# One block for two feed-forward layers and a displacement, with new positions in the scan

**Trace summary.** How to read it: one execution, slowest core, us unless ns; L and a number is a source line. 1 busy time by engine, 2 the same in 40 slices (tenths; PEclk the granted TensorE clock), 3 DMA queues, 4 the chain that set the end, 5 groups by cost and what they waited for, 6 DMA issues and landing times. The chain is left out here.

```text
span 4084.6 us, 46958 instructions
## 1 busy us (share of the span) xinstructions
PE 3228.0 (79%) x12680; PEld 2031.4 (50%) x12680; DVE 3592.1 (88%) x3923; ACT 2425.7 (59%) x4146; POOL 2657.4 (65%) x2125
## 2 busy tenths in 40 slices
PE   5877778787877778787877768787679997958998
PEld 2444444444444444444444444444447774536776
DVE  4999999999999999999999999999947876856786
ACT  4756575576657556665756665675536553646653
POOL 3888988979798888879888897889901100441110
PEclk7888878797888879797878879787689998979999
DMA  3020221202020220202021120202030113451112
GB/s 136 9 106 19 88 73 36 91 17 99 9 106 31 77 81 27 92 17 98 17 99 47 61 92 16 91 17 98 1 101 31 48 63 109 166 189 61 47 48 79
DMA packets 82123, 275.22 MB, mean 67 GB/s; under 512 B 15116, under 2 KB 23820, under 8 KB 65444
## 3 DMA queue, kind: packets, MB, share of 16 engines
q1 hardware_dynamic: 80916, 270.75, 18.3%
q10 hardware_dynamic: 912, 1.10, 0.1%
HBM read 229.88 MB, written 41.95 MB: 67 GB/s over the span
## 5 line engine op out<-in xcount | busy, mean ns | idle before, releaser
L644 POOL TENSOR_TENSOR slot<-dtu,b_rep 128x512 f32<-128x512 f32 x1536 | 1909.7, 1272 | 338.7 <-PE ysum L350 337.5
L350 PE MATMUL ysum<-ident,slot 128*128 128x128 f32 x6144 | 1035.8, 316 | 537.2 <-POOL slot L654 281.9
L535 ACT ACTIVATE state<-dt,aneg 128x512 f32<-128x512 f32 x1536 | 1040.8, 688 | 484.0 <-DVE slot L735 457.0
L350 PEld LDWEIGHTS ysum<-ident,slot 128*128 128x128 f32 x6144 | 821.3, 162 | 985.7 <-POOL slot L654 372.3
L735 DVE TENSOR_TENSOR slot<-state,c_rep 128x512 f32<-128x512 f32 x1248 | 835.8, 670 | 0.0
L727 DVE TENSOR_TENSOR_SCAN state<-state,carry,slot 128x512 f32<-128x512 f32 x624 | 792.6, 1277 | 23.3 <-issue 10.2
L727 DVE TENSOR_TENSOR_SCAN state<-state,slot 128x512 f32<-128x512 f32 x624 | 756.3, 1219 | 50.6 <-ACT state L535 27.0
L654 POOL TENSOR_TENSOR slot<-slot,c_rep 128x512 f32<-128x512 f32 x288 | 365.4, 1269 | 79.8 <-ACT carry L544 47.6
L1092 ACT ACTIVATE hid_f<-ph_f,bias_f 128x512 f32<-128x512 f32 x240 | 164.7, 691 | 198.8 <-PE ph_f L967 197.4
L544 ACT ACTIVATE carry<-state 128x1 f32<-128x1 f32 x624 | 102.2, 164 | 266.7 <-DVE slot L735 266.3
L967 PE MATMUL ph_f<-xh_f,w_f 128*128 128x512 f32 x720 | 215.5, 409 | 29.2 <-DVE xl_f L1224 16.8
(11 more groups left out here) (209 smaller groups left out, 4957.7 us busy)
## 6 DMA issues: line engine op xcount, KB each, us to landing
b_rep<-rows_of_b_and_c SPq DMA_DIRECT2D x64, 1024.0 KB, 4.6
c_rep<-rows_of_b_and_c SPq DMA_DIRECT2D x64, 1024.0 KB, 4.7
result_f<-between_layers SPq DMA_DIRECT2D x10, 1536.0 KB, 9.9
xn<-in_x SPq DMA_DIRECT2D x16, 768.0 KB, 4.4
xres<-in_x SPq DMA_DIRECT2D x16, 768.0 KB, 4.4
between_layers<-xres SPq DMA_DIRECT2D x16, 768.0 KB, 3.5
xn_f<-between_layers SPq DMA_DIRECT2D x8, 1536.0 KB, 6.3
xres_d<-between_layers SPq DMA_DIRECT2D x8, 1536.0 KB, 9.6
```

The costliest lines, as they stand in the source:

```text
L350: last = mm(ysum[:, cols], slot[:, (NS * k + n) % SLOTS, cols], ident[:], start=n == 0 and j == 0, stop=n == NS - 1, is_transpose=True, sk ...
L535: af(state[:, (NS * k + n) % BANKS], dt[:, k], ACT.Exp, scale=aneg[:, k, n:n + 1]).then_inc(exp_done, 1)
L644: tt(slot[:, q % SLOTS], dtu[:, k % 2], b_rep[:, n], ALU.mult).then_inc(dbu_done, 1)
```

**Starting point.**

| what | value |
|---|---|
| time, median of 3 runs | 4086.53 us (4086.5 to 4086.61) |
| time of the profiled execution | 4086.44 us |
| its span | 4084.6 us |
| mean granted clock of TensorE | 0.847 of full speed |
| busy: VectorE, TensorE, GpSimd, ScalarE | 88%, 79%, 65%, 59% |
| busy us: VectorE, TensorE, GpSimd, ScalarE | 3592.1, 3228.0, 2657.4, 2425.7 |

**Reference program.**

```python
x = x + mamba(ln_c(x))                    # scan over 1024 pixels, 768 channels, 16 states each
t = to_tokens(x)
t = t + ffn(ln_t(t), W1, b1, W2, b2)      # layer 0
x = from_tokens(t)
x = x + displace(ln_c(x), offset)         # 48 groups of 8 channels, each shifted and smoothed
t = to_tokens(x)
t = t + ffn(ln_t(t), W1', b1', W2', b2')  # layer 1

def bitlinear(x, W, b):                   # 5 groups along the rows of W, and 5 along the batch
    Wb = sign(wg - wg.mean()) per group wg of W
    y = x @ Wb.T + b
    return clip(y * 128 / (max|y of the image| + eps), -128 + eps, 128 - eps)   # images 0 to 4; 0 for images 5 to 7
def ffn(x, ...): return bitlinear(gelu(bitlinear(x, W1, b1)), W2, b2)
def displace(v, offset):                  # shift by the rounded offset, then a 5x5 Gaussian of the rest
    return depthwise_conv(shift(v, round(offset)), gaussian(offset - round(offset)))
```

**Patch.** The two feed-forward blocks and the displacement become one block, `layers`. Their tiles lie in one arena, so that they can be alive together: the raw weights lie where the signs will, the displacement's tiles share the space of the splits. Images of the displacement are taken in the order 5, 6, 7, 0 to 4, and a ninth normalisation, of image 0, is that of the second feed-forward layer. `f` counts feed-forward images 0 to 9, `d` the displacement's.

```diff
-    signals = {}
-    ffn(nc, 0, signals, between, between, tops, W1T_0, b1_0, W2T_0, b2_0)
-    displace(nc, signals, between, between, out, offset)
-    ffn(nc, 1, signals, between, out, tops, W1T_1, b1_1, W2T_1, b2_1)
+    layers(nc, between, out, tops, offset, (W1T_0, W1T_1), (b1_0, b1_1), (W2T_0, W2T_1), (b2_0, b2_1))
```

TensorE, in the last image of the first layer, then in the displacement and the second layer's first image:

```diff
                     for k in range(MT):
-                        down(i, k)
+                        down(f, k)
+                        if f == LAST[0] and k == 1:
+                            mean_of_d(0)
+                        if f == LAST[0] and k == 4:
+                            var_of_d(0)
+                        if f == LAST[0] and k == 8:
+                            mean_of_d(1)
...
+            for d in range(B):
+                axis(d, 0, ta, ta_done, x_full)
+                var_of_d(d + 1)
+                axis(d, 1, tc, tc_done, y_full)
+                if d + 2 <= B:
+                    mean_of_d(d + 2)
...
+            for m in range(MT):
+                if m == MEAN_BEFORE:
+                    norm_mean(FIRST[1] + 1)
+                if m == VAR_BEFORE:
+                    norm_var(FIRST[1] + 1)
+                up(FIRST[1], m, True)
```

The mean takes one tile that GpSimd has added, and waits for the scale of the image before; the factor of the scale is written to the PSUM bank and read from there:

```diff
-                    for t in range(CT):
-                        last = mm(ph[h][:], mean_w[:], xn[:, t, h * T:(h + 1) * T], start=t == 0, stop=t == CT - 1)
-                    last.then_inc(mean_full, 1)
+                    pe.wait_ge(normed_d, HALVES * d)
...
+                pe.wait_ge(x_summed_d, d + 1)
+                for h in range(HALVES):
+                    mm(ph[h][:], mean_w[:], xsum_d[:, half(h)], start=True, stop=True).then_inc(mean_d, 1)
...
-                    r = rstd[:, h * T:(h + 1) * T]
-                    af(r, r, ACT.Exp, scale=-0.5).then_inc(rstd_done, 1)
+                    af(ph[h][:], rstd[:, half(h)], ACT.Exp, scale=-0.5).then_inc(rstd_d, 1)
...
-                    v.tensor_tensor(xc[:, :, s], xc[:, :, s], rstd[:, s].unsqueeze(1).broadcast_to([P, CT, T]),
-                                    ALU.mult).then_inc(normed, 1)
+                    v.tensor_tensor(xc[:, :, half(h)], xc[:, :, half(h)],
+                                    ph[h][:].unsqueeze(1).broadcast_to([P, CT, T]), ALU.mult).then_inc(normed_d, 1)
```

VectorE's and GpSimd's order in the displacement:

```diff
+            for d in range(B):                       # VectorE
+                to_y(d)
+                if d > 0:
+                    to_c(d - 1)
+                scale_of_d(d + 1)
+                if d == SUM_IN[0]:
+                    for q in range(GROUPS):
+                        last = group_sum1(1, q)
+                    last.then_inc(summed, GROUPS)
+                if d == SUM_IN[1]:
+                    group_sum2(1)
...
+                if d + 2 <= B:
+                    for h in range(HALVES):
+                        center_of_d(d + 2, h)
...
+            for d in range(B):                       # GpSimd
+                if d + 2 <= B:
+                    sum_tiles_d(d + 2)
+                add_moved(d)
+                if d == B - 2:
+                    sum_tiles(FIRST[1] + 1)
```

`sum_tiles_d` is two additions of 128x1024, `add_moved` the three residual additions of an image, which wait for VectorE's `to_c`. ScalarE signs the second layer's weights in images 4 and 5 of the displacement. The constants of the mixer change too:

```diff
-POOL_N, POOL_LAG = (11, 13, 15), 8
+POOL_N, POOL_LAG = (0, 2, 12), 7
-COPY_Y, TURN_Y_AT, GATED_Y_AT = 4, (22, 38, 48, 71, 81, 0), (28, 43, 52, 73, 91, 5)
+COPY_Y, TURN_Y_AT, GATED_Y_AT = 4, (26, 34, 50, 67, 89, 0), (33, 40, 55, 71, 95, 5)
-OUT_IN, RES_AT = (BX, BY, BX), (9, 17, 17)
+OUT_IN, RES_AT = (BX, BY, BX), (11, 13, 18)
-MEAN_AT, CENTER_AT, SQUARE_AT, VAR_AT, RSTD_AT, SCALE_AT = 14, 19, 23, 16, 25, 27
+MEAN_AT, CENTER_AT, SQUARE_AT, VAR_AT, RSTD_AT, SCALE_AT = 13, 18, 26, 20, 29, 29
-GATE_AT, GATE_IN = (15, 18, 35, 48, 65, 66), (BX, BZ, BY, BX, BY, BZ)
-IN_AT, IN_IN = (23, 28, 30, 35, 39, 44), (BY, BZ, BX, BX, BY, BZ)
-CONV_IN_AT, CONV_AT = (33, 35, 38, 42, 46, 51), (33, 36, 38, 44, 46, 51)
-SILU_AT = (28, 41, 54, 79)
+GATE_AT, GATE_IN = (17, 21, 32, 48, 64, 65), (BX, BZ, BY, BX, BY, BZ)
+IN_AT, IN_IN = (27, 29, 31, 39, 42, 43), (BY, BZ, BX, BX, BY, BZ)
+CONV_IN_AT, CONV_AT = (35, 38, 39, 44, 50, 51), (34, 35, 37, 44, 49, 50)
+SILU_AT = (30, 41, 54, 75)
-XP_AT, XP_COPY_AT = 53, 61
-DT_AT, DT_IN = (58, 59, 60, 64, 6, 9), (BX, BY, BZ, BX, BZ, BZ)
-DT_READ_AT = (63, 65, 69, 71, 11, 15)
-DT_ADD_AT = (78, 79, 84, 94, 20, 23)
+XP_AT, XP_COPY_AT = 48, 60
+DT_AT, DT_IN = (55, 60, 62, 63, 5, 11), (BX, BY, BZ, BX, BZ, BZ)
+DT_READ_AT = (64, 68, 70, 72, 11, 19)
+DT_ADD_AT = (72, 73, 74, 90, 19, 33)
-DT_U_AT = 7
+DT_U_AT = 11
```

More of the change, by code:

```diff
@@ L800, with ln_index, sq_index @@
 MEAN_BEFORE, VAR_BEFORE = 6, 9
-TILE_SUM = MT * HALVES
-def ffn(nc, layer, signals, x_in, x_out, tops, W1T, b1, W2T, b2):
+FIRST = (0, FFN_B)
+LAST = (FFN_B - 1, 2 * FFN_B - 1)
+NPOS = 48
+CPP = DM // NPOS
+SIDE = 32
+SIDES = P // SIDE
+PPG = SIDE // CPP
+MAGIC = 1.5 * 2.0 ** 23
+NMAT = 2 * CT * PPG
+MOVED = tuple(range(FFN_B, B)) + tuple(range(FFN_B))
+SUM_IN, TOTAL_IN, SIGN_IN = (1, 2), 2, (4, 5)
+SETUP_STEPS = 19
+def ln_index(f):
+    return f if f < FFN_B else f - 1
+def sq_index(f):
+    return f - 1 if f < FFN_B else f - 3
@@ new lines, in layers @@
+        w2 = put("w2", [P, MT, DM], "w2", dt=F32R)
+        raw1 = put("raw1", [P, CT, HID], "w1")
+        raw2 = put("raw2", [P, MT, DM], "w2")
+        hid = put("hid", [P, MT, HW], "hid")
+        xc, ta, tb, tc = (hid[:, CT * j:CT * (j + 1)] for j in range(4))
+        xn = put("xn_l", [P, CT, HW], "xn")
+        sq = put("sq", [P, HALVES, CT, T], "sq")
+        rstd = put("rstd_l", [P, HW], "rstd")
+        xres = put("xres_l", [P, CT, HW], "xres")
+        y2 = put("y2", [P, CT, HW], "y2")
@@ L883, in _ @@
[L883 to L889, removed]
@@ L965, in up @@
-                    for part, x in enumerate((xh, xl)):
+                        pe.wait_ge(ln_read, HALVES * ln_index(f + 1) + h + 1)
+                    for p, src in enumerate((xh, xl)):
                         for t in range(CT):
-                            last = mm(ph[h][:], w1[:, t, m * P:(m + 1) * P], x[:, t, h * T:(h + 1) * T],
-                                      start=part == 0 and t == 0, stop=part == 1 and t == CT - 1)
+                            last = mm(ph[h][:], w1[:, t, m * P:(m + 1) * P], src[f // FFN_B][:, t, half(h)],
+                                      start=p == 0 and t == 0, stop=p == 1 and t == CT - 1)
@@ L969, in up, with down @@
                     last.then_inc(up_full, 1)
[L971 to L975, removed]
+            def down(f, k):
+                for p, (src, ready) in enumerate(((gh, g_hi), (gl, g_lo))):
+                    pe.wait_ge(ready, MT * f + k + 1)
+                    if k == 0 and p == 0 and f not in FIRST:
+                        pe.wait_ge(down_read, CT * HALVES * f)
@@ new lines, in image, with sign1 @@
+                        if f == LAST[0] and k == 9:
+                            nc.scalar.preload_act_table_set("natural_log_exp_and_others")
+                            act.wait_ge(tapped, 2)
+                            af(blocks[:], blocks[:], ACT.Exp, scale=-2.0).then_inc(gauss, 1)
+                            rstd_of_d(0)
+                    for m in range(CT):
+                        down_bias(f, m)
+            def sign1(layer, q):
+                act.wait_ge(means_done, q + 1 if layer == 0 else GROUPS + 3)
+                af(w1[:, :, group(HID, q)], raw1[:, :, group(HID, q)], ACT.Sign, bias=wmean[:, 0, q:q + 1]).then_inc(signed1, 1)
@@ new lines, in sign2, with square_of_d @@
+            def sign2(layer):
+                act.wait_ge(means_done, GROUPS + 1 if layer == 0 else GROUPS + 3)
+                for q in range(GROUPS):
+                    last = af(w2[:, :, group(DM, q)], raw2[:, :, group(DM, q)], ACT.Sign, bias=wmean[:, 1, q:q + 1])
+                last.then_inc(signed2, 1)
+            def square_of_d(d, h):
+                act.wait_ge(centered_d, HALVES * d + h + 1)
+                if d > 0:
+                    act.wait_ge(var_d, HALVES * (d - 1) + h + 1)
+                else:
+                    act.wait_ge(var_full, HALVES * FFN_B)
+                af(sq[:, h], xc[:, :, half(h)], ACT.Square).then_inc(squared_d, 1)
@@ new lines, in read_x @@
+            def read_x(d, t):
+                for j in range(2):
+                    act.wait_ge(x_full, 2 * (CT * d + t) + j + 1)
+                    if d > 0:
+                        act.wait_ge(tc_done, CT * (d - 1) + t + 1)
+                    o = tb[:, t, j * T:(j + 1) * T].rearrange("p (q c y) -> p q y c", q=2, y=SIDE)
+                    for q in range(2):
+                        last = af(o[:, q], pc[2 * t + j][:, q * 256:(q + 1) * 256].rearrange("p (y c) -> p y c", c=CPP), ACT.Copy)
+                    last.then_inc(x_read, 1)
@@ new lines, in _ @@
+            for f in range(FFN_B):
+                image(f, f > 0, f < LAST[0], f < LAST[0] - 1)
+            nc.scalar.preload_act_table_set("natural_log_exp_and_others")
+            for d in range(B):
+                for t in range(CT):
+                    read_x(d, t)
+                    if t < HALVES:
```

(197 more changed lines are left out.)

1185 lines of the change are left out of this document (544 added, 641 removed).

**After the run.** The edit saved 1.7% of the run time.

The changed kernel takes 4016.14 us (median of 4 runs, 4012.46 to 4020.15) against 4086.52 us (4 runs); ratio 0.9829, 95% interval 0.9812 to 0.9846. It is 70 us faster. The profiled execution took 4012.46 us, its span is 4010.7 us, so it is one of the quicker ones.

What follows compares the result with a forecast made beforehand. Before, it took barriers, cold starts and then TensorE to bound the part around the displacement, and VectorE the scan. Gains of 34, 33 and 25 us from 4086.5 us gave 3994 us, range 3940 to 4050.

Steps and rivals of the forecast that it cites:

- the three places: Start of the displacement, displacement up to the second layer's first maximum, and scan: gains of 34, 33 and 25 us.
- The sum of the parts: Whole kernel: gains of 34, 33 and 25 us taken from 4086.5 us, giving 3994 us.
- The start: Last first-layer image to first shift: normalisation and matrices made inside that image, 12 to 14 us longer; 34 us gained.
- The displacement's GpSimd cycle: Displacement: GpSimd's sum for image d+2 stands behind image d-1's residual and ahead of TensorE's next shift; period 28.5 us.
- its four terms: One displacement image: first residual tile ready after 10.5 us, then 10.9, 5.0 and 1.8 us; period 28.5 us.
- taking the cycle away: Displacement: without the GpSimd cycle the kernel would take about 3950 us instead of 3994 us.
- The second stretch: First shift to second layer's first maximum across the rows: 213 + 41 = 254 us instead of 287.5; 33 us gained.
- its 41 us: Second layer's start: up matmuls taking 41 us, weights ready and first image already normalised, up to the first maximum.
- The mixer: Scan: ScalarE's copy no longer waits for GpSimd's last product, so VectorE idles less; 25 us gained, with much doubt.
- The way to slower: Scan: new positions starve VectorE, doubling its idle time to lose over 100 us; kernel ends at 4125 us; slower 0.05.

**Why the prediction was right, and where it was off.**

**The cause.** The kernel got 70 us faster mostly because the two feed-forward blocks and the displacement became one. This block brings 47 of the 70 us (4062.97 us with the mixer's new constants alone, 4016.14 us with the whole change), and the constants bring 22 us (4062.97 beside 4085.0 us). The traces show where the block gains. From the reading of the first layer's result to the displacement's first shift it was 49.1 us and is 1.4 us; from the last shift to the second layer's first up matmul it was 57.8 us and is 3.8 us. Against these 102 us stand a first layer that takes 20.7 us longer up to the reading of its result, and a displacement that takes 221.1 instead of 175.0 us.

Runs show two parts of the block. With the displacement's mean made by TensorE as before, the kernel took 3990.35 us, so GpSimd's additions for the mean cost 26 us. With the factor of the scale put back in SBUF it took 4044.25 us, so the factor in the bank is worth 28 us here. In the kernel before, the same factor in the bank was worth nothing (4087.03 beside 4086.68 us). The joins themselves were not undone alone: their share is read from the distances in the traces, and no run shows it by itself.

**The time** was predicted as 3994 us, and 4016 us were measured, within the range of 3940 to 4050. The direction and the three places were right. The sum of the parts was 92 us against 70 measured.

**The start: 34 us predicted, 27 measured.** It was to come from making the first normalisations and the matrices inside the first layer's last image, at the price of a longer image as VectorE has more to do. That is what happened, but the price was too low. It was put at 12 to 14 us and came to 16.6 us (35.7 to 52.3 us), and the first layer up to there took 4 us longer. The forecast named VectorE's work alone; TensorE's rows show some 9 us of its own means and variance among the down matmuls, and 7.46 us of waiting for VectorE's scale, whose factor lies in the bank that the next mean needs. With the factor put back in SBUF that wait was 2.77 us and the image still took 50.4 us, so on balance the bank accounts for some 2 us of it.

**The displacement's GpSimd cycle: the right step, and a size that came out near by luck.** The forecast was that in each image the first residual tile, GpSimd's three residual additions, its two additions for the mean and TensorE's mean follow each other. The period was predicted as 28.5 us (its four terms, 10.5, 10.9, 5.0 and 1.8 us, add up to 28.2) and came to about 29.2 us. The step that named the cause held: with GpSimd's sums before its residuals and the load before the store the period fell to 20.8 us and the kernel to 3985.74 us, with the same instructions. But the residual additions were priced at 10.9 us from a row that had a slowdown in it. Beside VectorE's scale with both inputs in SBUF they had taken longer; they took 8.6 us. That saving was eaten by the mean, 3.3 to 3.8 us where 1.8 was put, as TensorE's granted clock was only 0.50 and 0.54 in two of them, after 9.6 us of idle time, and by the first residual tile, taken up by GpSimd 11.9 to 12.8 us into an image instead of 10.5. The period of the kernel before was misread too: it was 23.4 us, not about 21. And taking the cycle away was priced at 44 us (3950 instead of 3994 us); it brought 26 us with the mean on TensorE and 30 us with both orders changed.

**The second stretch: 33 us predicted, 12.6 measured.** This is the term that missed most. It runs from the first shift to the second layer's first maximum. The shifts were to take 213 us up to the first up matmul and took 225 us (3391.1 to 3616.0), above all because the second image took 38.8 us and not 28.5: its first residual addition began only at 3432.5 us, after GpSimd had waited 25.2 us for a transfer issued behind the store of the first layer's last image. The up matmuls were to take 41 us and took 49.9 us: among them stand three waits for VectorE (1.87, 1.88 and 2.35 us) and the next image's mean and variance (2.07 and 5.31 us). The forecast does not say which of these its 41 us held.

**The factor in the bank was not priced at all,** though it stands in the change. With it undone the kernel took 4044.25 us, 28 us more. In the kernel before it was worth nothing: there the period fell only from 23.4 to 22.7 us, as TensorE's mean of 5.3 us then followed the scale, and the first shift came 7.1 us later. So its worth hangs on what sets the period. The Trainium skill ("SBUF — State Buffer", Who interferes with whom) says that a VectorE instruction with two SBUF inputs contends with a GpSimd one that reads SBUF, while one with at most one SBUF input, outside certain modes, does not. The runs agree: 6.86 and 11.60 us with two, 3.38 and 8.57 us with one.

**The mixer: 25 us predicted, 22 us measured with the constants alone,** 34.5 us in the pair of profiled executions. The size came out right by luck, as the reason held only in small part. It was to come from VectorE's idle time ahead of two groups of its scan, mostly for ScalarE, whose copy of the turned sum would wait less. But that idle time fell only from 68.6 to 66.8 us with the constants alone, and VectorE's waits for the decay in all by 4.4 us (58.1 to 53.7 us). The larger items were the wait for the output projection (16.4 to 1.2 us) and 10.2 us of issue, which is gone from VectorE's list of waits. Which constant did it was not tried.

**The way to slower,** starved VectorE in the mixer, did not come: VectorE was busy 2771.9 us of the first 2950 us before and 2793.0 us with the new constants.

**What to carry to other kernels.**

When work is moved to an idle engine, look at where it stands in that engine's order and who waits for it: 4.7 us of additions an image cost 26 us in all here because they stood behind a residual and ahead of a matmul. Follow such a cycle through the queue that issues the transfers too: with GpSimd's order mended alone the kernel took 2 us less and the displacement with the first up matmuls 12.6 us less, with SyncE's mended as well 30 and 39.7 us. And a duration read from a trace holds for the neighbours that it had there: a price taken beside a contending instruction is wrong once that neighbour changes.

**What the runs showed of the hardware.**

- VectorE and GpSimd slowed each other when VectorE read both inputs from SBUF beside GpSimd's additions. In the kernel before, and in the changed kernel with the factor put back in SBUF, two scales took 6.8 to 6.9 us and three additions 11.6 us; in the changed kernel, and in the kernel before with the factor in the bank, 3.4 us and 8.6 us.
- It is not only the scale. In the first layer's last image of the changed kernel, GpSimd's second addition of x took 3.21 us instead of 2.35 us while VectorE's rows beside it stretched, 4.55 us for two additions of the residual where one alone took 1.22 us, and 2.82 us for a split that otherwise took 0.69 us. That they slow each other there is read from the rows; no run changed it. VectorE's rows, then GpSimd's:

```profile
3365.92 4.55 DVE L1554 SCALAR_TENSOR_TENSOR y<-y,xres_l 128x1024 f32<-128x1024 f32 x2
...
3370.39 2.82 DVE L1516 TENSOR_SCALAR gh<-g 128x1024 fp32r<-128x1024 f32 x1
```

```profile
3366.99 2.40 POOL L1847 TENSOR_TENSOR xsum<-xn_l 128x1024 f32<-128x1024 f32 x1 [42.66 <-DMA xn_l<-between_layers]
3369.47 3.21 POOL L1849 TENSOR_TENSOR xsum<-xsum,xn_l 128x1024 f32<-128x1024 f32 x1
```

- The 17 loads of x of 1.5 MB took 6.3 us in the median from issue to landing in the changed kernel. With GpSimd's sums one image earlier, where the load was issued just behind a store and another load of that size, the median was 11.3 us.
- The time varied more from run to run with the mixer's new constants. With the old ones 13 runs lay between 4084.51 and 4087.82 us; with the new ones four runs of a kernel spread by 3.8 to 12.3 us (3987.84 to 3991.68, 4012.46 to 4020.15, 3979.5 to 3991.79). No run here explains it.
